# B and C in the DRAM scratch: one piece of 4 KB for each broadcast load

**Profile.** One profiled execution on the slowest core, in us unless ns is written; L12 is line 12 of the kernel. 1 busy time (PEld: TensorE's weight loads), 2 busy tenths in 40 slices (PEclk: granted clock), 3 DMA queues, 4 the chain that ended last, 5 costly groups with the idle time before them and its releaser, 6 DMA issues.

```text
span 297.4 us, 4481 instructions; the slowest of 8 cores (286.2 to 297.4 us)
## 1 busy us (share of the span) xinstructions
PE 203.5 (68%) x1457; PEld 187.6 (63%) x1457; DVE 177.8 (60%) x493; ACT 180.5 (61%) x417; POOL 73.2 (25%) x68
## 2 busy tenths in 40 slices
PE   6799899999998999588680175000100476999993
PEld 5799899999997899486580063000000364889893
DVE  2839646333555797858829659682019848965422
ACT  2875375269558998768954346679105703676761
POOL 2010302000100008746709409652700001002101
PEclk9699999999999999979997565555555597999999
DMA  5896000000002999520520881534999210000000
GB/s 131 254 256 148 19 3 2 0 7 0 2 1 47 119 134 134 115 25 17 69 61 4 71 72 42 64 57 72 72 76 76 67 45 1 2 0 0 11 1 9
DMA packets 17426, 17.00 MB, mean 57 GB/s; under 512 B 1806, under 2 KB 14076, under 8 KB 17404
## 3 DMA queue, kind: packets, MB, share of 16 engines
q1 hardware_dynamic: 17212, 16.45, 36.1%
q10 hardware_dynamic: 192, 0.28, 0.3%
HBM read 16.47 MB, written 0.26 MB: 56 GB/s over the span
## 4 chain that ended last, share of the span: by engine, by line
PE 30%; DMA 25%; DVE 16%; issue 13%; POOL 7%; ACT 5%; SPq 2%; POOLq 0%; DVEq 0%; ACTq 0%
DMA bc<-bc_scratch 22%; PE work L1189 9%; POOL drive L467 5%; PE work L1106 3%; PE work L1172 3%; DVE drive L911 3%; PE work L1108 3%; PE work L1107 3%; ACT hid L991 2%; PE p_mix L1106 2%; PE p_mix L1108 2%; PE p_mix L1107 2%; DMA bc_scratch<-xdbl 2%; SPq L540 2%; DVE acc L745 1%
## 5 line engine op out<-in xcount | busy, mean ns | idle before, releaser
L991 ACT ACTIVATE hid<-work,cols 128x256 f32<-128x256 f32 (+1 forms) x192 | 70.7, 440 | 33.1 <-PE work L1108 21.2
L1189 PE MATMUL work<-w,hid 128*128 128x128 f32 x640 | 78.0, 276 | 0.0
L1189 PEld LDWEIGHTS work<-w,hid 128*128 128x128 f32 x640 | 74.4, 192 | 0.6 <-issue 0.3
L467 POOL TENSOR_TENSOR drive<-dtu,bc 128x1024 f32<-128x1024 f32 x17 | 43.4, 2581 | 57.4 <-issue 30.3
L1062 ACT ACTIVATE p_y<-after,a_neg 128x512 f32<-128x512 f32 (+1 forms) x64 | 34.7, 575 | 19.1 <-DVE drive L881 18.4
L1106 PE MATMUL work<-x_hi,w_hi 128*128 128x256 f32 x128 | 41.8, 326 | 6.5 <-ACT hid L991 5.0
L745 DVE SCALAR_TENSOR_TENSOR acc<-work,cw,acc 128x128 f32<-128x128 f32 x80 | 24.6, 345 | 24.0 <-PE work L1189 23.1
L1108 PE MATMUL work<-x_hi,w_lo 128*128 128x256 f32 x128 | 37.4, 292 | 0.0
L1107 PE MATMUL work<-x_lo,w_hi 128*128 128x256 f32 x128 | 37.3, 291 | 0.0
L881 DVE SCALAR_TENSOR_TENSOR drive<-p_y,drive 128x512 f32<-128x512 f32 (+1 forms) x64 | 33.1, 550 | 5.5 <-ACT p_y L1062 3.0
L1077 ACT ACTIVATE decay<-dt_own,a_neg 128x128 f32<-128x128 f32 x64 | 19.0, 387 | 26.8 <-DVE drive L911 26.8
(11 more groups left out here) (153 smaller groups left out, 319.4 us busy)
## 6 DMA issues: line engine op xcount, KB each, us to landing
bc<-bc_scratch SPq DMA_DIRECT2D x20, 512.0 KB, 13.3
w<-in_L_ffn_W SPq DMA_DIRECT2D x8, 256.0 KB, 7.7
w1f<-in_L_ffn_W SPq DMA_DIRECT2D x7, 256.0 KB, 5.8
drive<-in_L_attn_conv_w SPq DMA_DIRECT2D x1, 512.0 KB, 6.8
xs<-in_tokens SPq DMA_DIRECT2D x1, 384.0 KB, 6.7
w1f<-in_L_ffn_W ACTq DMA_DIRECT2D x1, 256.0 KB, 3.2
drive<-in_L_attn_in_proj_w SPq DMA_DIRECT2D x1, 256.0 KB, 5.3
xs<-in_tokens SPq DMA_DIRECT2D x1, 128.0 KB, 3.3
```

The costliest lines, as they stand in the source:

```text
L467: return ops.tensor_tensor(dst, x, b, ALU.mult)
L991: s.activation(hid_part(f, e, m), bank(("w1", f, e, m))[:, 0:P * PASSES[f][1]], ACT.Gelu, bias=b1_col[:, e * M + m:e * M + m + 1]).then_in ...
L1189: last = t_.matmul(bank(step)[:, j * D:j * D + D], hid_part(f, e, m)[:, j * P:j * P + P], w2[:, e, m, :], start=m == 0, stop=m == M - 1)
```

**Timings so far.**

| | before |
|---|---|
| median of 3 runs | 299.78 us |
| profiled execution: time, span of the slowest core | 299.79 us, 297.4 us |
| spans of the 8 cores | 286.2 to 297.4 us |
| busy PE, DVE, ACT, POOL | 203.5, 177.8, 180.5, 73.2 us |
| DMA | 17426 packets, 17.00 MB |
| chain that ended last: share of the loads of B and C | 22% |

**Task.**

```python
x_dbl = x @ x_proj_w
dt_low, Bm, Cm = jnp.split(x_dbl, [DT_RANK, DT_RANK + D_STATE], axis=-1)
dt = jax.nn.softplus(dt_low @ dt_proj_w + dt_bias)
A = -jnp.exp(A_log)
def step(h, inp):
    u_t, dt_t, B_t, C_t = inp
    dA = jnp.exp(dt_t[:, :, None] * A)
    dBu = dt_t[:, :, None] * B_t[:, None, :] * u_t[:, :, None]
    h = dA * h + dBu
    y_t = jnp.einsum('bdn,bn->bd', h, C_t)
    return (h, y_t)
```

**Modification.** The scratch becomes one flat tensor. Each region's 32 rows lie together in it, row after row with only that region's tokens, and a load takes its rows as one flat run of 4 x 256 floats.

```diff
+            def units_of(u):
+                return REGIONS[region_of(u)] if u < OWN else (OWN,)
+
+            def kept_rows(units):
+
+                n = 2 * NS * W
+                piece = bc_dram[n * units[0]:n * (units[0] + len(units))]
+                return piece.rearrange("(n t) -> n t", n=2 * NS)
+
             def load_bc(u):
                 sync.wait_ge(xdbl_read, u + 1)
-                sync.dma_start(bc_dram[:, W * u:W * u + W], bc_rows).then_inc(bc_stored, 16)
+                units = units_of(u)
+                at = W * units.index(u)
+                sync.dma_start(kept_rows(units)[:, at:at + W], bc_rows).then_inc(bc_stored, 16)
...
-                src = bc_dram[row:row + n, W * units[0]:W * units[0] + tokens].rearrange("(a n) t -> a n t", a=1)
-                sync.dma_start(loaded_part(name, r, i, tokens),
-                               src.to_broadcast([P, n, tokens])).then_inc(loaded_by(name, r, i)[0], 16)
+                src = kept_rows(units)[row:row + n, :].rearrange("(a n) t -> a (n t)", a=1)
+                sync.dma_start(bc[:, load_slot(name, r, i), :], src.to_broadcast([P, 4 * W])).then_inc(
+                    loaded_by(name, r, i)[0], 16)
...
-    args.append(nc.dram_tensor("bc_scratch", (2 * states, tokens), F32, kind="Internal").ap())
+    args.append(nc.dram_tensor("bc_scratch", (2 * states * tokens,), F32, kind="Internal").ap())
```

**Forecast.** The loads of B and C were taken to bound the middle of the kernel. Ending 31.3 us of vector engine waits, less 3.5 us, leaves about 28 us off 300 us: predicted 272 us, range 263 to 283.

**Effect.** New time over old: 0.919, so faster.

The kernel takes 275.64 us (median of 4 runs, 274.62 to 276.36) against 300.13 us for the kernel before on the same chip (median of 4 runs): a ratio of 0.919, 95% interval 0.914 to 0.925. That is 24.5 us less, inside the range and 3.6 us above the predicted 272.

What follows compares the result with a forecast made beforehand.

Steps and rivals of the forecast that it cites:

- That faster loads would bring most of 28 us: Loads of B and C in the middle of the kernel: ending their waits on the vector engine saves about 28 us.
- 31.3 us of waits of VectorE in four places: Waits for loads on the path: 1.66 us at 112.7, 6.51 at 156.8, 19.10 at 221.7, 4.05 at 242.4.
- Most of a packet's time is not its bytes: Loads of B and C: about 215 ns for a 1 KB packet, 270 ns for 2 KB, so fewer, larger packets are quicker.
- 290 to 380 ns for 4 KB: Packet time after the change, 170 to 230 GB/s: a 512 KB load takes 2.3 to 3.1 us instead of 6.8.
- 128 partitions read the same place at a fixed rate: Rival: that DRAM place gives bytes, not packets, at a fixed rate; kernel stays at 300 us; chance of within 1% 0.03.
- the 3.5 us taken off: Deduction from 31.3 us: PE nearly full until 120 us; GpSimd's multiplications and ACT's decays release the scans one by one.

**Why the prediction held, and which step of it was wrong.**

**The main cause of the 24.5 us is the pitch of the rows, not the size or number of pieces.** In the kernel before, the rows of B and C that a load reads lay exactly 4 KB apart in DRAM. With only that changed to 5 KB (the scratch's rows a quarter longer, pieces of 1 and 2 KB as before, 17426 packets as before) the kernel took 274.20 us against 296.67, ratio 0.923 (0.916 to 0.930); the change made has 0.919 (0.914 to 0.925). With rows close together (256 bytes between those of the own unit, 512 between those of the first region) and again the old pieces, it took 272.94 us against 297.33, ratio 0.918. No run shows a further gain from one piece of 4 KB.

**That faster loads would bring most of 28 us: right.** The prediction read 31.3 us of waits of VectorE in four places, all for these loads, and took off 3.5. The four waits are gone, the loads land 6.0 us after their issue (median) instead of 13.3, and the time fell by 24.5 us.

**"Most of a packet's time is not its bytes", and so larger pieces are quicker: wrong, and this was the step that named the cause.** It divided the busy DMA engines by the bytes moved (about 215 ns for 1 KB, 270 ns for 2 KB) and read the two as a fixed cost plus a little for bytes. Those were means over two kinds of packets. By the trace's records, the own unit's 1 KB packets had a median of 46 ns before, and the 4 KB packets after have 159: nearly in step with the bytes. The mean before was 155 ns because 17% of the packets took over 300 ns; at 5 KB apart 2% do and the mean is 61. The trace of the kernel before held a warning, where weights are loaded, from 8 to 14 us:

```profile
DMA packets 1712, 1.60 MB, mean 267 GB/s; under 512 B 104, under 2 KB 1206, under 8 KB 1712
...
q1 hardware_dynamic: 1712, 1.60, 92.4%
```

That is 52 ns a packet for packets of about 1 KB in the mean, with the engines 92% busy. A cost that belongs to any packet would have been there too. What the old pitch added was, in the mean, about the same for either size: 155 against 61 ns for the own unit's 1 KB (94 more than at 5 KB apart), 212 against 123 for the first region's 2 KB (89 more). So the kernel before did have a cost of some 90 ns a packet in the mean, but it belonged to the pitch. Whether fewer, larger pieces would have helped at the old pitch no run shows. The estimate of 290 to 380 ns for 4 KB was also too high (244 in the mean for the own unit, 235 for the first region), and the new layout did better because it takes away the pitch as well. So the time came out right partly by luck: the change alters pitch and size at once, and with rows off the old pitch nothing here shows a gain from larger pieces.

**The rival, "128 partitions read the same place at a fixed rate": wrong too.** With the same broadcast and rows 256 bytes apart the own unit's packets have a mean of 61 ns, with another row of weights for each partition 53. Sharing costs little beside the 155 ns of before.

**The size of the sum: the 3.5 us taken off were too few.** On one core (core 5) the four waits of 31.3 us had given 24.7 us by the end of the mixer. The waits at 112.7 and 156.8 us (8.2 us) gave about 4.5 us by the last fold; the stretch from the last fold to the end of the mixer gave 20.2 of its 23.2 us, and there the prediction had also left out a fifth wait, 1.15 us at 236. With the own unit alone in one piece the kernel took 278.55 us, and 5.6 us more were gained with all units' rows close.

The prediction took 3.5 us off for the PE, GpSimd's multiplications and the decays; it left out that GpSimd, no longer kept waiting by the loads, multiplies just when VectorE has short steps on its path. On the same core three of them stretch from before to after: 0.60 to 2.56, 0.43 to 2.33, and 0.18 to 2.33 us, together 6.0. The first and the third were short on all 8 cores before; after, the first is stretched on 6 and the third on all 8. The second had been stretched on 4 cores already (1.25 to 2.48 us) and is so on all 8 after. In the kernel after, the two cores with the first one short have the shortest spans, 264.8 and 266.5 us against 269.0 to 272.9. With GpSimd held back at those places all three were short on all cores, though another step and the first scans stretched instead. That the whole kernel gains by it is not shown: with GpSimd held it took 272.10 us, a ratio of 0.915 (0.907 to 0.922), which overlaps the 0.919 of the change.

The Trainium skill, page "SBUF — State Buffer", section "Who interferes with whom", has a rule for these stretches: VectorE and GpSimd share one pair of SBUF ports; a VectorE instruction with two SBUF inputs contends for it with a GpSimd instruction that reads SBUF, and one in a 2-port mode, which tensor_scalar can enter, waits in full when GpSimd issued first. By that rule, the trace agrees: the stretched ones are a TENSOR_TENSOR of two SBUF inputs (2.33 us) and two TENSOR_SCALARs, and each ends with GpSimd's instruction or within 0.4 us of it. Further, the products with C no longer wait for loads, but the sum over states on the PE ends last there: on core 5 2.26 us of wait before the first gating with the output.

**What to carry to other kernels.**

Where a DMA runs slow with its engines full, look at how the rows that it reads lie before making the pieces larger: change the pitch alone (room behind each row; here 1 KB behind rows of 4 KB was enough) and time it; that is a one-number experiment. Take the median of the packets beside the mean; if they are far apart, the cost is not one of every packet, and a fit through means of two sizes misleads. When a wait goes away, check what that wait had kept apart: here it was GpSimd's multiplications and short steps of VectorE.

**What the runs showed of the hardware.**

- Broadcast loads from rows exactly 4 KB apart: 1 KB packets of 155 ns in the mean, median 46. At 1.25 KB 61 ns, at 5 KB 61, at 2 KB 75. What makes some packets slow is not shown, nor whether rows 4 KB apart are slow where partitions don't share them. The Trainium skill, page "DMA: Bandwidth & Descriptors", section "Latency and other measured facts", tells that row pitches of 4 and 8 MiB halve the rate of copies (207 to 103 GB/s) and that padding by 4 KiB restores it. The runs here show the same kind of effect at a pitch as small as 4 KB, on rows that all partitions share, and that 1 KB more ends it.
- A broadcast in itself was hardly slower than loads with a row for each partition: 61 against 53 ns a packet.
- The stretch by GpSimd reaches scans too: the three first scans took 6.70 us without and 8.85 us beside a multiplication of GpSimd.
